# Weighted one-hots at the head of the retrieval stage: comparison on VectorE, multiplication on GpSimd

### What does this kernel compute?

```python
def _L3_ffn_ref(x, Wq, keys, e_down, e_up):
    ...
    final_scores, pk_idx = jax.lax.top_k(all_scores, K)
    final_indices = jnp.take_along_axis(all_indices, pk_idx, axis=-1)
    w_down = e_down[final_indices]
    w_up = e_up[final_indices]
    hidden = jnp.einsum('btd,bthkd->bthk', x, w_down)
    hidden = jax.nn.silu(hidden)
    hidden = hidden * jax.nn.relu(final_scores)
    out = jnp.einsum('bthk,bthkd->btd', hidden, w_up)
    return out
...
x = x + jnp.tanh(g_ffn[3]) * _L3_ffn_ref(_layernorm(x, axis=-1), L3_ffn_Wq, L3_ffn_keys, L3_ffn_e_down, L3_ffn_e_up)
```

### What does the change do?

From block 4 on, up to block 25, VectorE makes the four oh1 of a block with one comparison (128x512) in place of four compare-and-multiply instructions, then oh2 with a second one, and then reports the block. GpSimd waits for that report, multiplies oh1 in place by the weights, and adds one to a new semaphore, for which TensorE now waits as well. GpSimd's 22 multiplications stand in its program behind the first ten gathers. Blocks 0 to 3 and 26 to 87 are made as before.

```diff
+    HW, weighed = 4, ph.sem("weighed")
...
         for j in range(ND):
             gather(up_rows, gu, gu_in, added, j)
+        for n in range(HW, N0 + 2):
+            pool.wait_ge(oh_ready, n + 3)
+            pool.tensor_tensor(oh1[n % 2][:, :, :], oh1[n % 2][:, :, :],
+                               first[:, 1, n * GR:(n + 1) * GR].unsqueeze(2).to_broadcast([P, GR, P]), ALU.mult).then_inc(weighed, 1)
...
-        def weigh(n, h, ahead=None):
+        def weigh(n, h, sem=None, value=0):
 
             pe.wait_ge(oh_ready, n + 3)
-            if ahead is not None:
-                pe.wait_ge(oh1_ready, ahead)
+            if sem is not None:
+                pe.wait_ge(sem, value)
             pe.wait_ge(G_ready, n + 1)
...
-                    weigh(n + h + N0, h, n + h - 1 if late else None)
+                    weigh(n + h + N0, h, oh1_ready if late else weighed, n + h - 1 if late else N0 - HW + h + 1)
...
-        with pe.Fori(0, N0 // 2) as i:
-            for h in range(2):
-                weigh(2 * i + h, h)
+        for n in range(HW):
+            weigh(n, n % 2)
+        with pe.Fori(HW // 2, N0 // 2) as i:
+            for h in range(2):
+                weigh(2 * i + h, h, weighed, 2 * i + h - HW + 1)
...
+        def unweighed(n, h):
+            dve.wait_ge(g_ready, n + 1)
+            dve.tensor_tensor(oh1[h][:, :, :], io[:, :].unsqueeze(1).to_broadcast([P, GR, P]),
+                              first[:, 0, bass.ds(n * GR, GR)].unsqueeze(2).to_broadcast([P, GR, P]), ALU.is_equal)
+            dve.tensor_tensor(oh2[h][:, :, :], io[:, :].unsqueeze(1).to_broadcast([P, GR, P]),
+                              second[:, bass.ds(n * GR, GR)].unsqueeze(2).to_broadcast([P, GR, P]), ALU.is_equal).then_inc(oh_ready, 1)
...
-        with dve.Fori(2, N0 // 2 + 1) as i:
-            for h in range(2):
-                one_hots(2 * i + h, h)
+        with dve.Fori(HW // 2, N0 // 2 + 1) as i:
+            for h in range(2):
+                unweighed(2 * i + h, h)
```

### What did one profiled run look like?

One profiled execution on the slowest core, in us unless ns is written; L12 is line 12 of the kernel. 1 busy time (PEld: TensorE's weight loads), 2 busy tenths in 40 slices (PEclk: granted clock), 3 DMA queues, 4 the chain that ended last, 5 costly groups with the idle time before them and its releaser, 6 DMA issues. The chain is left out here.

```text
span 1718.6 us, 23770 instructions
## 1 busy us (share of the span) xinstructions
PE 1368.2 (80%) x6614; PEld 1018.8 (59%) x6614; DVE 1422.7 (83%) x3130; ACT 936.3 (54%) x1967; POOL 554.0 (32%) x583
## 2 busy tenths in 40 slices
PE   3888458886999668466674991799889999989897
PEld 2444224444788533345533881698878788867676
DVE  5999979985877687798489999989898799977775
ACT  3477746652333162676434442388787788834332
POOL 0000015443110023100023224137675576755542
PEclk9899879998999866688876996999999999999999
DMA  6230020000000130454200002168887788878764
GB/s 217 92 126 13 0 80 0 0 0 1 1 1 1 32 118 1 135 191 165 56 1 8 36 26 77 47 207 259 235 259 231 219 247 244 254 219 248 218 187 143
DMA packets 92337, 197.44 MB, mean 115 GB/s; under 512 B 16040, under 2 KB 25896, under 8 KB 91488
## 3 DMA queue, kind: packets, MB, share of 16 engines
q0 software_dynamic: 27168, 90.98, 18.6%
q1 hardware_dynamic: 65088, 105.56, 18.3%
HBM read 181.04 MB, written 15.47 MB: 114 GB/s over the span
## 5 line engine op out<-in xcount | busy, mean ns | idle before, releaser
L2511 POOL DMA_INDIRECT L3f_gd<-rows,idx x160 | 184.7, 1155 | 197.2 <-DVE L3f_gd L2745 170.6
L2511 POOL DMA_INDIRECT L3f_gu<-in_L_ffn_e_up,idx x160 | 173.9, 1087 | 75.2 <-issue 46.0
L2579 PE MATMUL L3f_o_ps<-L3f_euh,L3f_ath 128*128 128x512 f32 x352 | 149.0, 423 | 22.3 <-DVE L3f_atl L2723 19.1
L2567 PE MATMUL L3f_h_ps<-L3f_xh,L3f_edh 128*128 128x512 f32 (+1 forms) x384 | 145.4, 379 | 9.4 <-DVE L3f_xl L2729 9.4
L2567 PE MATMUL L3f_h_ps<-L3f_xl,L3f_edh 128*128 128x512 f32 (+1 forms) x384 | 144.7, 377 | 0.0
L2567 PE MATMUL L3f_h_ps<-L3f_xh,L3f_edl 128*128 128x512 f32 (+1 forms) x384 | 144.5, 376 | 0.0
L1030 POOL TENSOR_TENSOR wgu<-L0f_hid,magic 128x1408 bf16<-128x1408 f32 x16 | 45.2, 2825 | 307.6 <-DVE L0f_hid L1101 307.6
L2579 PE MATMUL L3f_o_ps<-L3f_euh,L3f_atl 128*128 128x512 f32 x352 | 141.1, 401 | 0.0
L2579 PE MATMUL L3f_o_ps<-L3f_eul,L3f_ath 128*128 128x512 f32 x352 | 140.8, 400 | 0.0
L2551 PE MATMUL L3f_g_ps<-L3f_oh 128*128 128x128 f32 x704 | 98.6, 286 | 46.5 <-DVE L3f_oh L2710 41.6
L2719 DVE TENSOR_TENSOR L3f_at<-L3f_at,L3f_G 128x512 f32<-128x512 f32 (+1 forms) x96 | 62.0, 646 | 80.0 <-ACT L3f_at L2623 56.2
(11 more groups left out here) (584 smaller groups left out, 3733.7 us busy)
## 6 DMA issues: line engine op xcount, KB each, us to landing
L3f_eu<-in_L_ffn_e_up SPq DMA_DIRECT2D x96, 256.0 KB
L3f_ed<-in_L_ffn_e_down SPq DMA_DIRECT2D x96, 256.0 KB
L2x_ed<-in_L_ffn_e_down SPq DMA_DIRECT2D x32, 256.0 KB, 3.3
rows<-L2x_eo SPq DMA_DIRECT2D x32, 256.0 KB, 2.6
wgu<-in_L_ffn_w_gate_upT SPq DMA_DIRECT2D x4, 1408.0 KB, 7.9
X<-in_x SPq DMA_DIRECT2D x4, 1024.0 KB, 10.2
L0x_V<-in_ctxT SPq DMA_DIRECT2D x8, 512.0 KB, 4.1
L1f_C<-in_ctx SPq DMA_DIRECT2D x2, 2048.0 KB, 13.2
```

The source lines that it names most:

```text
L2511: pool.indirect_dma_start(buf[j % ND][:, :], None, table, bass.IndirectOffsetOnAxis(ap=idx[:, j:j + 1], axis=0)).then_inc(sem[j % ND], 16)
L2567: last = pe.matmul(h_ps[h][:, 0:cols], lhsT=w[h][:, c, :], rhs=x[:, c, 0:cols], start=(c == 0 and m == 0), stop=(c == DC - 1 and m == 2))
L2579: last = pe.matmul(o_ps[a][:, :], lhsT=w[h][:, a * P:(a + 1) * P], rhs=x[h][:, :], start=False, stop=False)
```

### How fast was the old version?

| | |
|---|---|
| time, median of 3 runs | 1715.93 us (1714.3 to 1716.83) |
| time of the profiled execution | 1720.57 us |
| span of the profiled execution | 1718.6 us |
| granted TensorE clock, mean of the span | 0.899 |
| TensorE busy | 1368.2 us (80%) |
| VectorE busy | 1422.7 us (83%) |
| ScalarE busy | 936.3 us (54%) |
| GpSimd busy | 554.0 us (32%) |
| stretch 1075 to 1110 us, within the head: TensorE, VectorE, ScalarE, GpSimd busy | 25.12, 33.72, 12.54, 4.82 us of 35 |
| granted clock in that stretch | 0.94 |

### What was expected?

The prediction took the two-buffer round through VectorE, GpSimd and TensorE to bound the head: 5.9 us lost in blocks 6 to 21, about 4.5 at the start, about 1 at the end; 1715.9 + 11.4 = 1727 us, range 1720 to 1735.

### Did it help?

The edit cost 1.1% of the run time.

| | before | after |
|---|---|---|
| time, median (lowest to highest), 10 runs each, same chip | 1715.17 us (1704.4 to 1722.55) | 1732.14 us (1726.68 to 1741.46) |
| ratio after to before, 95% interval | | 1.0107 (1.008 to 1.0135) |
| span of the profiled execution | 1718.6 us | 1728.7 us |
| first one-hot of the stage | 1063.58 us | 1063.86 us |
| first product with the experts | 1110.23 us | 1127.81 us |

The kernel became slower: 1.0107 of 1715.17 us is 18.4 us (13.7 to 23.2 us by the interval). The ratio is formed from all the runs and differs somewhat from that of the two medians (1.0099). The head alone became 17.3 us longer.

The account below looks back on a forecast made before the run.

Parts of the forecast that it names:

- VectorE's saving: In the head, one 128x512 comparison (about 0.6 us) replaces four small instructions (1.10 us); a block costs VectorE about 1.28 us.
- A block each 2.0 us, from two buffers and three handovers: Blocks 6 to 21: VectorE, GpSimd, TensorE and three handovers take 4.0 us per two blocks, before 3.26; 5.9 us lost.
- The wait as the reason: In the head, two buffers keep block n + 2 from beginning before block n is multiplied, against a 1.28 us pace.
- The late start: At the head's start, GpSimd multiplies block 4 only after its last early gather, delaying block 6: about 4.5 us lost.
- The last pair: At the end of the changed blocks, the last pair has a longer way to TensorE's end: about 1 us lost.
- The other side: Head: handovers overlap, gathers end early, VectorE's 1.28 us sets the pace; saves 7 us, 1709 us; chance of faster 0.05.

### Why was the prediction right or wrong?

**The main cause, outright.** VectorE and GpSimd hardly work at the same time on these instructions. With the multiplication left out, the head of the stage took 40.16 us and a block 1.36 us. With the same products done by GpSimd into a tile that nobody waits for, the head took 55.84 us, and VectorE, in step with GpSimd and never idle, needed 2.05 us a block, because a product held one of its two comparisons each time (1.52 us in place of 0.68). Before the change a block took 1.63 us and the head 46.65 us. So the collision by itself costs more than the change saves.

In the changed kernel a second cause stands beside it: the wait of two buffers in a chain of three engines, with TensorE at its low clock. From block 6 to block 22, 37.4 us in place of 26.5, VectorE lost 4.3 us to held comparisons and stood idle for 12.3 us until TensorE had multiplied; the matmuls took 1.70 to 2.07 us in most blocks and not 1.15. The two causes don't add up, as one comes in where the other goes. With TensorE's pauses filled by matmuls on zeros the clock was full and VectorE waited only 0.28 us before a block, but every first comparison was held: 2.27 us a block in place of 2.34. With four buffers VectorE waited for nobody, and one comparison of every block was held: 2.05 us, and the head 56.09 us in place of 63.95, some 3 us of it at the start. No run has the wait without the collision. Two blocks of the changed kernel that ran at the low clock with no comparison held took 2.37 us each, so there the wait was enough; what it would cost without any collision stays open.

The Trainium skill, "SBUF — State Buffer", section "Who interferes with whom", says that VectorE shares one pair of SBUF ports with GpSimd, and that a VectorE instruction with two SBUF inputs contends with a GpSimd instruction that reads SBUF. The traces agree: a comparison that met a product took up to 1.53 us in the change, and 1.52 us with the products that nobody waits for, in place of 0.69. The same section of the Trainium skill says that single-tensor scalar instructions can enter a mode that takes the shared pair too, which fits the old small ones (1.83 us for four in place of 1.10). The section "Summary: rules for kernel authors" of that page of the Trainium skill says that the second of the two to issue blocks fully until the first finishes; here comparison and product, back to back, took 1.47 us a pair, less than 0.61 us (what a comparison adds alone) and 1.04 us together, so part of each overlapped. That these ports are the place of the collision is the Trainium skill's account; the runs show the collision, not the place.

**Direction and size.** Slower was forecast, by 11 us (1727 us); 1732.14 us was measured, 18.4 us by the ratio (13.7 to 23.2). The time lies in the upper part of the range (1720 to 1735 us), but the sum left out the collision. Of the head's 17.3 us, 3.6 us came before block 6, 10.9 us from there to block 22 and 2.8 us behind it; the prediction had 4.5, 5.9 and 1.

**VectorE's saving.** It was put at 1.28 us a block in place of 1.63. Right: without the product the comparisons ran at 1.36 us a block, and the kernel took 0.9962 of before (0.9938 to 0.9985), 6.5 us less. But only there: next to the products VectorE never had this saving.

**A block each 2.0 us, from two buffers and three handovers.** This step failed. It took durations that each engine had by itself and added the handovers: 2.0 us a block, 5.9 us lost from block 6 to block 22. Measured were 2.34 us a block and 10.9 us. The runs showed two things in its place. The collision was not in the sum at all: with TensorE at full clock throughout, its pauses filled with matmuls on zeros, the product of the block before made every first comparison last 1.39 us in place of 0.69, and a block took 2.27 us. The lower clock stood beside the sum as some microseconds: at it the matmuls took 2.07 us where the sum had 1.15. GpSimd's product was put at 1.25 us and took 1.04, so that error went the other way. That 2.0 us is near the 2.05 us which VectorE and GpSimd need side by side with no wait at all is luck.

**The wait as the reason.** The prediction held two buffers to be what keeps VectorE's pace out of reach. In the changed kernel they do hold VectorE back, by the 12.3 us of idle time. But they are not what keeps 1.28 us out of reach: with four buffers VectorE had no idle time and still needed 2.05 us a block, over the 1.63 us of before, and that kernel was still slower than before (1.0054, 1.0034 to 1.0074).

**The late start.** Put at about 4.5 us, because GpSimd multiplies only after its ten gathers. Measured: VectorE began block 6 3.9 us later than before, and 0.3 us of that is a later start of the stage. The path was right: GpSimd's gathers, its first product, then TensorE. That the size came close is in part luck, as two errors met: the gathers ended 1.5 us earlier in the stage than in the trace of before (16.0 against 17.5 us after the first one-hot), and the matmuls of blocks 4 and 5 took 3.77 us for the two, where the sum had 1.15 for one. In the run with four buffers the gathers again took 17.7 us.

**The last pair.** Put at 1 us; from block 22 on VectorE to the first product with the experts it took 7.2 us in place of 4.4, 2.8 us more. The lower clock is in it: the matmuls of blocks took 2.07 us there, where the sum had 1.15.

**The other side.** The time of 1709 us asked for handovers that hide and a VectorE that goes on undisturbed. With the multiplication left out VectorE did go on so, and 1707.23 us was measured, where the kernel before had 1713.17; with the product no arrangement tried here was faster than before.

### What carries over to other kernels?

Before work goes from VectorE to GpSimd, look in the trace for places where both are busy, and compare the durations of the same VectorE instruction with and without GpSimd beside it: here 0.69 against 1.38 to 1.53 us. If they stretch, work moved to GpSimd saves VectorE nothing, unless VectorE is idle at that moment: here a block went from 1.63 to 2.05 us at best. A chain of engines with two buffers brings its own wait; more buffers take away that part and no more.

### What did the runs show of the hardware that was not expected?

GpSimd's product stretches too: 1.04 us when it begins first and VectorE runs into it, 1.42 us in the run with four buffers, where it begins inside a comparison (0.15 us after its start). The compare-and-multiply instructions with one tensor of 128x128 are held like the large comparison, up to 1.20 us in place of 0.34 next to the products that nobody waits for.

TensorE's clock did not stay at one level in the head of the change: blocks of 1.15 and of 2.07 us follow each other, with a granted clock of 0.70 from 1085 to 1121 us, TensorE busy 25.9 of 36 us. In the head of before, where TensorE was busy 17.9 of 25 us from 1085 to 1110, nearly the same share, the clock was 1.00. The share counts matmuls at the low clock with their longer time, and what sets the two apart was not tried further. With TensorE's pauses filled by matmuls on zeros the clock of the changed kernel was 1.00 as well.
